# A graph network with two mixture-of-experts layers: straight GpSimd and VectorE programs in the experts stages, z4 kept in SBUF, and a last stage that issues its loads at once

## The edit

In the experts stages the programs of GpSimd and VectorE are written out for all T tiles, with constant semaphore values and with indices read straight from the tables of the route stage, so the index tile and its copies, the waits at the turn boundary and eight small DMAs at the start go away. TensorE, ScalarE and SyncE keep their loops for all turns but the last, which is written out without the work for tiles beyond the last. The route stage makes no spare entries. The normalised x (z4) is kept in SBUF in `layer.rows`, beside the copy in DRAM that the gathers read, and VectorE adds it to x between the tiles of the second experts stage. The last stage has one semaphore for each load, issues the loads of one result on SyncE and of the other on ScalarE without waits, and adds both into x. Left out of the diff below are declarations and the removed bodies that the section above shows.

```diff
--- before.py
+++ after.py
...
@@ -1595,17 +1595,11 @@
                 vec.tensor_tensor(is_low[:, part, :], low_b[:, part].unsqueeze(2).to_broadcast([P, NT, P]),
                                   up_b[:, 0:P].unsqueeze(1).to_broadcast([P, NT, P]), ALU.is_equal).then_inc(hot, 1)
 
-            step(vec.tensor_tensor(at_least[:, 0:T, :], up[:, 0:T].unsqueeze(2).to_broadcast([P, T, X]),
+            step(vec.tensor_tensor(at_least[:, :, :], up[:, 0:T].unsqueeze(2).to_broadcast([P, T, X]),
                                    t[:, 1, :].unsqueeze(1).to_broadcast([P, T, X]), ALU.is_ge))
-            step(vec.memset(tile_f[:, :], 0.0))
-            step(vec.tensor_reduce(tile_f[:, 0:T], at_least[:, 0:T, :], AX.X, ALU.add))
+            step(vec.tensor_reduce(tile_f[:, :], at_least[:, :, :], AX.X, ALU.add))
             step(vec.tensor_scalar(tile_f[:, :], tile_f[:, :], float(X - 1), None, ALU.min))
             step(vec.tensor_copy(in_turn(r.tile_expert), by_stream(tile_f)))
-
-            for at in range(T, T + B, STREAMS):
-                step(vec.tensor_copy(r.tile_expert[:, at:at + STREAMS], r.tile_expert[:, T - STREAMS:T]))
-            vec.memset(r.read_idx[:, T:], 0)
-            vec.memset(r.write_idx[:, T:], 2 * NP)
             vec.wait_ge(listed, 1)
             filled, place_no, is_second, spare = v
 
@@ -1636,7 +1630,7 @@
             last.then_inc(listed, 1)
 
 
-def experts(c, r, name, table, w1, b1, w2, b2, act_func):
+def experts(c, r, name, table, w1, b1, w2, b2, act_func, addend=None):
 
 
 
@@ -1661,16 +1655,14 @@
         down_b = sb("down_b", [P, STREAMS, D])
         hidden = sb("hidden", [P, 2, KF, P])
         result = sb("result", [P, B, D])
-        idx = sb("idx", [P, 2, B], U32)
-        first_sent = sb("first_sent", [1, B])
         arrived = c.sems(name, *(f"arrived{q}" for q in range(B)))
         sent = c.sems(name, *(f"sent{q}" for q in range(B)))
         up_in = c.sems(name, *(f"up_in{s}" for s in range(STREAMS)))
         up_b_in = c.sems(name, *(f"up_b_in{s}" for s in range(STREAMS)))
         down_in = c.sems(name, *(f"down_in{s}" for s in range(STREAMS)))
         down_b_in = c.sems(name, *(f"down_b_in{s}" for s in range(STREAMS)))
-        staged, go, flipped, cols_ready, up, hidden_ready, down, result_ready = c.sems(
-            name, "staged", "go", "flipped", "cols_ready", "up", "hidden_ready", "down", "result_ready")
+        flipped, cols_ready, up, hidden_ready, down, result_ready = c.sems(
+            name, "flipped", "cols_ready", "up", "hidden_ready", "down", "result_ready")
 
         passed = c.sem(f"{name}_passed")
 
@@ -1678,42 +1670,29 @@
         block = own.enter_context(c.nc.Block())
         out = c.dram["expert_out"]
         turns = T // B
+        assert addend is None or NT <= T // 2
         table_w1 = w1.rearrange("e (k p) f -> e p k f", p=P)
         table_w2 = w2.rearrange("e (k p) d -> e p k d", p=P)
         table_b2 = b2.rearrange("e (a d) -> e a d", a=1).to_broadcast([X, P, D])
 
         @block.gpsimd
         def _(pool):
-            def gather(q):
+            def gather(n):
+                q = n % B
                 pool.indirect_dma_start(rows[:, q, :], None, table[:, :],
-                                        bass.IndirectOffsetOnAxis(idx[:, 0, q:q + 1], 0)).then_inc(arrived[q], 16)
-
+                                        bass.IndirectOffsetOnAxis(r.read_idx[:, n:n + 1], 0)).then_inc(arrived[q], 16)
+
+            for n in range(B):
+                gather(n)
+            for n in range(T):
+                if n + B < T:
+                    pool.wait_ge(flipped, n + 1)
+                    gather(n + B)
+                pool.wait_ge(result_ready, n + 3)
+                pool.indirect_dma_start(out[:, :], bass.IndirectOffsetOnAxis(r.write_idx[:, n:n + 1], 0),
+                                        result[:, n % B, :], None).then_inc(sent[n % B], 16)
             for q in range(B):
-
-                pool.dma_start(first_sent[0:1, q:q + 1], c.eps[0:1, 0:1]).then_inc(sent[q], 16)
-            pool.tensor_copy(idx[:, 0, :], r.read_idx[:, 0:B]).then_inc(staged, 1)
-            pool.wait_ge(staged, 1)
-            for q in range(B):
-                gather(q)
-            with pool.Fori(0, turns) as i:
-                for q in range(B):
-                    pool.wait_ge(arrived[q], i * 16 + 16)
-                    pool.wait_ge(sent[q], i * 16 + 16)
-                pool.sem_inc(go, 1)
-                pool.tensor_copy(idx[:, 0, :], r.read_idx[:, bass.ds(i * B + B, B)])
-                pool.tensor_copy(idx[:, 1, :], r.write_idx[:, bass.ds(i * B, B)]).then_inc(staged, 1)
-                pool.wait_ge(staged, i + 2)
-                for q in range(B):
-                    pool.wait_ge(flipped, i * B + (q + 1))
-                    pool.sem_inc(go, 1)
-                    gather(q)
-                    pool.wait_ge(result_ready, i * B + (q + 3))
-                    pool.sem_inc(go, 1)
-                    pool.indirect_dma_start(out[:, :], bass.IndirectOffsetOnAxis(idx[:, 1, q:q + 1], 0),
-                                            result[:, q, :], None).then_inc(sent[q], 16)
-            for q in range(B):
-                pool.wait_ge(sent[q], turns * 16 + 16)
-                pool.wait_ge(arrived[q], turns * 16 + 16)
+                pool.wait_ge(sent[q], turns * 16)
 
         @block.sync
         def _(sp):
@@ -1742,13 +1721,18 @@
                 e = expert(b)
                 for buf, table, arrival in weights_of(b):
                     sp.dma_start(buf, table[e]).then_inc(arrival, 16)
-            with sp.Fori(0, turns) as i:
-                e = [expert(i * B + q) for q in range(B + STREAMS)]
-                for q in range(B):
+
+            def turn(i, ahead):
+                e = [expert(i * B + q) for q in range(ahead + STREAMS)]
+                for q in range(ahead):
                     load(i, q, e[q + STREAMS], e[q])
+
+            with sp.Fori(0, turns - 1) as i:
+                turn(i, B)
+            turn(turns - 1, B - STREAMS)
             for b in range(STREAMS):
                 for _, _, arrival in weights_of(b):
-                    sp.wait_ge(arrival, 16 * (T // STREAMS + 1))
+                    sp.wait_ge(arrival, 16 * (T // STREAMS))
 
         @block.tensor
         def _(pe):
@@ -1774,11 +1758,14 @@
             flip(0, 16, None)
             flip(1, 16, None)
             first(0, 0, 16)
-            with pe.Fori(0, turns) as i:
+
+            def turn(i, more):
                 for q in range(B):
                     b = q % 2
-                    flip(q + 2, i * 16 + (32 if q + 2 >= B else 16), i * B + (q + 1))
-                    first(q + 1, i * B + (q + 1), i * (16 * B // STREAMS) + 16 * ((q + 1) // STREAMS + 1))
+                    if more or q + 2 < B:
+                        flip(q + 2, i * 16 + (32 if q + 2 >= B else 16), i * B + (q + 1))
+                    if more or q + 1 < B:
+                        first(q + 1, i * B + (q + 1), i * (16 * B // STREAMS) + 16 * ((q + 1) // STREAMS + 1))
                     s = q % STREAMS
                     pe.wait_ge(down_in[s], i * (16 * B // STREAMS) + 16 * (q // STREAMS + 1))
                     pe.wait_ge(hidden_ready, i * B + (q + 2))
@@ -1787,6 +1774,10 @@
                         last = pe.matmul(c.bank[4 + b][:, 0:D], hidden[:, b, f, :], down_w[:, s, f, :],
                                          start=(f == 0), stop=(f == KF - 1))
                     last.then_inc(down, 1)
+
+            with pe.Fori(0, turns - 1) as i:
+                turn(i, True)
+            turn(turns - 1, False)
 
         @block.scalar
         def _(act):
@@ -1804,9 +1795,14 @@
 
             act.sem_inc(hidden_ready, 1)
             unit(0, 0, 16)
-            with act.Fori(0, turns) as i:
-                for q in range(B):
+
+            def turn(i, units):
+                for q in range(units):
                     unit(q + 1, i * B + (q + 1), i * (16 * B // STREAMS) + 16 * ((q + 1) // STREAMS + 1))
+
+            with act.Fori(0, turns - 1) as i:
+                turn(i, B)
+            turn(turns - 1, B - 1)
 
         @block.vector
         def _(vec):
@@ -1815,50 +1811,21 @@
             for q in range(2):
                 vec.wait_ge(flipped, q + 1)
                 vec.tensor_copy(cols[:, q, :, :], split_columns(c.bank[q])).then_inc(cols_ready, 1)
-            with vec.Fori(0, turns) as i:
-                for q in range(B):
-                    b = q % 2
-                    vec.wait_ge(flipped, i * B + (q + 3))
-                    vec.wait_ge(up, i * B + (q + 1))
+
+            for n in range(T):
+                b, stream = n % 2, n % STREAMS
+                if n + 2 < T:
+                    vec.wait_ge(flipped, n + 3)
+                    vec.wait_ge(up, n + 1)
                     vec.tensor_copy(cols[:, b, :, :], split_columns(c.bank[b])).then_inc(cols_ready, 1)
-                    vec.wait_ge(sent[q], i * 16 + 16)
-                    s = q % STREAMS
```

(121 more changed lines are left out.)

## What the kernel has to compute

```python
xn = _layernorm(x, axis=-1)
x = x + _L0_gnn_ref(xn, src, dst, ...) + _L0_mix_ref(xn[None], ...)[0]
x = x + _L0_ffn_ref(_layernorm(x, axis=-1)[None], ...)[0]     # 16 experts, 256 -> 512 -> 256, relu
xn = _layernorm(x, axis=-1)
x = x + _L1_gnn_ref(xn, src, dst, ...) + _L1_mix_ref(xn[None], ...)[0]
x = x + _L1_ffn_ref(_layernorm(x, axis=-1)[None], ...)[0]     # 8 experts, 256 -> 256 -> 256, gelu

# _L1_ffn_ref, tokens = layernorm(x), which the kernel calls z4
rw, re = jax.lax.top_k(jax.nn.softmax(tokens @ router_w.T), 2)
rw = rw / jnp.maximum(rw.sum(-1, keepdims=True), 1e-12)
combine = zeros.at[jnp.arange(N)[:, None], re].set(rw)
out = tokens
for e in range(8):
    h = jax.nn.gelu(tokens @ w1[e] + b1[e], approximate=False)
    out = out + combine[:, e:e + 1] * (h @ w2[e] + b2[e])
```

## The kernel as it stood

| what | value |
|---|---|
| time, median of 3 runs | 3218.6 us (3215.93 to 3221.95) |
| the profiled execution | 3221.16 us, span 3219.5 us |
| mean granted TensorE clock | 0.652 of full speed |
| PE busy | 1499.0 us (47%) |
| VectorE (DVE) busy | 1464.0 us (45%) |
| ScalarE (ACT) busy | 506.6 us (16%) |
| GpSimd (POOL) busy | 1982.1 us (62%) |
| eight small DMAs at the start of the second experts stage | 4.17 us of GpSimd |
| last group in the last stage: its last addition ends, the span ends | 3213.46 us, 3219.5 us |
| gathers of the experts stages | 136, 975 ns each |
| scatters of the experts stages | 120, 984 ns each |

### Its profile

One profiled execution on the slowest core, in us unless ns is written; L12 is line 12 of the kernel. 1 busy time (PEld: TensorE's weight loads), 2 busy tenths in 40 slices (PEclk: granted clock), 3 DMA queues, 4 the chain that ended last, 5 costly groups with the idle time before them and its releaser, 6 DMA issues. The chain is left out here.

```text
span 3219.5 us, 31830 instructions
## 1 busy us (share of the span) xinstructions
PE 1499.0 (47%) x6317; PEld 1042.3 (32%) x6317; DVE 1464.0 (45%) x3679; ACT 506.6 (16%) x1358; POOL 1982.1 (62%) x2103
## 2 busy tenths in 40 slices
PE   5537776358993644476766500000572000044770
PEld 4215554347992322233343200000331000034660
DVE  4546666461125355455533443443644444457223
ACT  3002221122224411011122100000310000023220
POOL 1777777605551177777766777776477777740761
PEclk8767887558996676556565555555755555575895
DMA  6666666416435366666655666665466666630436
GB/s 202 220 234 215 208 223 207 149 39 198 146 116 172 115 233 215 217 217 215 217 165 186 208 210 210 209 205 172 128 210 210 209 206 205 211 110 33 143 117 189
DMA packets 234374, 586.95 MB, mean 182 GB/s; under 512 B 54312, under 2 KB 123720, under 8 KB 234312
## 3 DMA queue, kind: packets, MB, share of 16 engines
q0 software_dynamic: 97856, 265.95, 28.3%
q1 hardware_dynamic: 136456, 320.33, 26.6%
HBM read 321.96 MB, written 264.15 MB: 182 GB/s over the span
## 5 line engine op out<-in xcount | busy, mean ns | idle before, releaser
L692 DVE SCALAR_TENSOR_TENSOR walk_state<-walk_state,walk_mark,walk_ring 128x256 f32<-128x256 f32 x1664 | 805.6, 484 | 967.1 <-DMA walk_ring<-a,walk_idx 600.6
L665 POOL DMA_INDIRECT walk_ring<-a,walk_idx x832 | 793.8, 954 | 294.9 <-issue 178.5
L665 POOL DMA_INDIRECT walk_ring<-h,walk_idx x416 | 406.0, 976 | 250.2 <-DVE walk_state L702 123.8
L665 POOL DMA_INDIRECT walk_ring<-support,walk_idx x416 | 405.9, 976 | 188.6 <-issue 96.0
L745 PE MATMUL bank<-ident,walk_state 128*128 128x128 f32 x8 | 2.8, 448 | 792.2 <-DVE walk_state L692 792.2
L745 PEld LDWEIGHTS bank<-ident,walk_state 128*128 128x128 f32 x8 | 1.2, 204 | 794.7 <-DVE walk_state L692 794.0
L1770 PE MATMUL bank<-experts_cols,experts_up_w 128*128 128x128 f32 x1496 | 196.3, 283 | 18.3 <-SPq L1735 10.2
L1770 PEld LDWEIGHTS bank<-experts_cols,experts_up_w 128*128 128x128 f32 x1496 | 184.5, 199 | 20.9 <-issue 18.7
L1787 PE MATMUL bank<-experts_down_w,experts_hidden 128*128 128x256 f32 x736 | 182.1, 385 | 0.0
L1828 DVE TENSOR_TENSOR experts_result<-bank,experts_down_b 128x256 f32<-128x256 f32 x120 | 51.0, 425 | 288.4 <-PE bank L1787 288.4
L1712 POOL DMA_INDIRECT expert_out<-experts_result,experts_idx x120 | 118.1, 984 | 92.9 <-DVE experts_result L1828 68.1
(11 more groups left out here) (403 smaller groups left out, 2662.5 us busy)
## 6 DMA issues: line engine op xcount, KB each, us to landing
state<-walk_state SPq DMA_DIRECT2D x128, 896.0 KB
state<-walk_state SPq DMA_DIRECT2D x128, 768.0 KB
walk_ring<-a,walk_idx POOLq DMA_INDIRECT x832, 2.7
walk_mix_cols<-z_cols SPq DMA_DIRECT2D x20, 640.0 KB, 6.2
experts_up_w<-in_L_ffn_w SPq DMA_DIRECT2D x18, 512.0 KB, 8.2
experts_down_w<-in_L_ffn_w SPq DMA_DIRECT2D x18, 512.0 KB, 4.7
walk_ring<-support,walk_idx POOLq DMA_INDIRECT x416, 2.8
walk_ring<-h,walk_idx POOLq DMA_INDIRECT x416, 2.8
```

What stands on the lines that cost most here:

```text
L665: pool.indirect_dma_start(ring[:, j, :], None, table[:, :], bass.IndirectOffsetOnAxis(idx[:, h, j:j + 1], 0)).then_inc(arrived[j], 16)
L692: vec.scalar_tensor_tensor(out=state[:, j, :], in0=state[:, (j - 1) % RING, :], scalar=mark[:, h, j:j + 1], in1=ring[:, j, :], op0=join, o ...
```

## Measured

Faster: a run takes 1.8% less time than it did.

The changed kernel takes 3161.29 us (median of four runs, 3156.47 to 3166.62) against 3219.84 us before (3215.93 to 3221.95): a ratio of 0.9822, 95% interval 0.9805 to 0.984, or 58.5 us faster (1.8%). The profiled execution is the fastest of the four, 3156.47 us with a span of 3154.7 us.

What follows compares the result with a forecast made beforehand. GpSimd was taken to bound the second experts stage, PE the first, and a load chain the last stage. Savings of 29 + 4 + 1 + 22 = 56 us gave 3163 us, range 3147 to 3182.

Steps and rivals of the forecast that it cites:

- 29 us in the second experts stage: Second experts stage: saving counted from removing turn boundaries (21 us), eight idle gathers (10.3 us) and small start DMAs, not all counting.
- 4 in the first: First experts stage: bound by PE, so only start and tail can gain, 4 us.
- 1 in the route stages: Route stages: the shorter tables give 1 us over both routes.
- 22 in the last stage: Last stage: 56.3 us chain of five rounds becomes 34 us with all loads issued at once, 22 saved.
- GpSimd sets the pace there at 2.57 us per tile: Second experts stage: a gather and a scatter with their gaps cost GpSimd 2.57 us per tile, while PE needs about 2.0.
- the straight program keeps the 0.30 us before each issue: Second experts stage: straight code does not spare GpSimd's 0.30 us gap, since a straight fetch elsewhere shows the same.
- the part of the term that stood for the idle gathers: Second experts stage: removing the last turn's eight idle gathers takes away 10.3 us, within the 29 us term.
- PE sets the pace: First experts stage: PE is the bound, busy 30.00 of 30 us at full clock, with GpSimd at 16.11.
- the prediction's tail: First experts stage: the end of the stage, which together with its start can gain 4 us.
- DVE set the end: Last stage: 5 us to first load, 23.5 us of DVE operations, 6 us before last store ends, 34 us.
- The additions of z4: Second experts stage: the 25 additions fall into idle time of DVE, busy 7.25 of 25 us.
- The slower case of the prediction: Unrolled programs, 120 tiles long: over 0.55 us more per tile in instruction fetches, ending at 3229 us; slower given chance 0.01.

## Afterwards

### Why the prediction was right, and which of its terms were not

The prediction was 3163 us, 56 us faster, as a sum of four terms: 29 us in the second experts stage, 4 in the first, 1 in the route stages, 22 in the last stage. Measured were 3161.3 us and 58.5 us. The four stretches measured 21.8, 9.8, 0.2 and 24.7 us in the two traces, 56.5 us together. So that the sum came within 2 us was in part luck: two misses, 7 us too much and 6 us too little, cancelled.

**The main cause** is GpSimd's program in the two experts stages, 28.7 of 56.5 us, and the new last stage, 23.7 us. With GpSimd's old program alone put back (its loop, the boundary waits, the index tile and copies, the idle gathers and the small DMAs) the kernel took 3194.4 us, where the kernel before took 3223.8 us beside it, and the experts stages (the second and the first) were 21.1 and 7.6 us longer. With the old last stage alone put back it took 3190.3 us, and that stage was 23.7 us longer; that its loads are the reason, and not the third load and the additions that left with them, is the reading of the trace below. By stage lengths these two make 52.4 of the 56.5 us.

**Second experts stage: the pace was right, and its end was missed.** The prediction said that GpSimd sets the pace there at 2.57 us per tile, that the straight program keeps the 0.30 us before each issue, and that boundaries, idle gathers and small DMAs go, of which 29 us count. That holds: eight tiles took 20.5 us in the middle of the changed stage, 2.57 us each. The last scatter ended 181.5 us after the stage's start before and 152.9 us after: 28.6 us earlier. Then a drain of GpSimd, which had been 2.0 us, took 9.2 us, with nothing running and no DMA traffic from 3113 to 3122 us, so that the barrier opened only 21.8 us earlier. That step was missing in the prediction: it took the gain at the last issue for the gain at the barrier. With the eight idle gathers put back the last scatter ended 7.7 us later, but the drain fell to 1.86 us, and the stage grew by only 0.9 us. So the part of the term that stood for the idle gathers, 10.3 us in the prediction, was worth about 1 us to the barrier. Between the pieces the rest divides like this: the boundary waits alone bring back 9.4 us, the small DMAs of the start 3.2 us, the idle gathers 0.9 us, together 13.5 of the 21.1 us of the whole old program. The missing 7.6 us are what the pieces leave out: in the old program a boundary also has two copies and a longer way from them to the next gather, as the timeline of the kernel before shows.

```profile
3136.69 0.19 POOL L1703 COPY experts_idx<-graph_read_idx 128x8 uint32 x1 [2.17 <-DMA expert_out<-experts_result,experts_idx]
3136.82 0.18 POOL L1704 COPY experts_idx<-graph_write_idx 128x8 uint32 x1
...
3137.90 0.99 POOL L1688 DMA_INDIRECT experts_rows<-z,experts_idx  x1 [0.89 <-POOL experts_idx L1704]
```

From the last scatter's issue to the next gather that is 3.4 us (3134.52 to 3137.90): 2.17 us of waiting, two copies to 3137.00 and 0.89 us. Where only the waits were put back the gap was 2.29 us at the same kind of boundary. Over the six inner boundaries the gaps come to 12.8 us above the usual 0.30 us with the waits alone, 18.6 us with GpSimd's whole old program and 19.9 us in the kernel before, so 6 to 7 us more, which is about the missing part. That the copies cause it was worked out from these rows; they were not put back alone.

**First experts stage: the wrong step is "only start and tail can gain: 4 us", as a size.** The place was right: PE sets the pace (30.00 of 30 us before), and boundary waits put back cost only 0.6 us. The start was undersized. Ahead of the first gather stood small DMAs of 4.2 us, so that the gather went out after the first weight loads. The first gather and the first transpose, before and then after:

```profile
727.84 1.04 POOL L1688 DMA_INDIRECT experts_rows<-z,experts_idx  x1 [0.28 <-POOL experts_idx L1694]
...
735.68 1.11 PE L270 MATMUL bank<-ident,experts_rows 128*128 128x128 f32 x4 [17.63 <-DMA experts_rows<-z,experts_idx]
```

```profile
721.26 0.97 POOL L1682 DMA_INDIRECT experts_rows<-z,routes_read_idx  x1 [43.44 <-POOLq L109]
...
725.72 0.69 PE L270 MATMUL bank<-ident,experts_rows 128*128 128x128 f32 x2 [9.20 <-DMA experts_rows<-z,routes_read_idx]
```

Before, the transpose came 12.5 us into the stage, after, 4.5 us in. The gather not only started 4.7 us earlier relative to the stage, its rows were also there 3.5 and not 6.8 us after the end of its issue. With the small DMAs alone put back the stage was 5.5 us longer; with the idle gathers alone, 2.3 us. By VectorE's results the eighth of the stage came 5.5 us earlier after the change (43.3 and not 48.8 us in), and the last eight took 27.6 and not 29.9 us. The second of these is there with GpSimd's old program put back as well, so it belongs to the other engines, whose last turn has no work for tiles beyond the last; the prediction's tail. The Trainium skill's page "DMA: Bandwidth & Descriptors", section "Queues, rings and completion order", says that a DMA engine takes turns between the queues that have work, packet by packet. The trace agrees as far as it goes: over both stages of the changed kernel a gather lands 2.8 us after the start of its issue (the median), and the first one of the kernel before, issued behind the first weight loads, took 7.8 us to the transpose that waited for it. That the loads are the cause is not shown, as they were not moved alone.

**Last stage: right, 22 predicted and 24.7 measured.** The prediction had DVE set the end: 5 us for the first load, 23.5 us of operations, 6 us for the last store. Measured were 6.5 us for the first load, 20.9 us for fifty operations, with five gaps of 0.11 us where the prediction had ten of 0.28 us, and 4.2 us from the last operation to the end of the span. The transfers take nearly as long, as the view of the DMA queues for that stage shows in its row of GB/s over forty slices: about 350 GB/s, engines nearly full, until the stores are done.

```profile
GB/s 10 74 164 264 341 366 354 383 359 346 349 345 349 350 350 346 346 349 350 346 350 345 351 348 348 350 380 386 386 385 386 386 383 388 265 48 350 349 89 0
DMA packets 9841, 9.84 MB, mean 310 GB/s; under 512 B 240, under 2 KB 9840, under 8 KB 9840
```

At 350 GB/s the 9.84 MB are 28 of the 32.5 us, so by this estimate a faster sum on DVE would bring little more here; no run tried it.

**The additions of z4 and the unrolled programs cost nothing that can be seen.** The additions are 25 of 415 ns beside other work of DVE, which is busy 11.4 of 30 us. With GpSimd's old program but the additions and VectorE's straight program in place, the second experts stage was 185.0 us, against 185.7 us before. The slower case of the prediction, that long straight programs would pay over 0.55 us per tile in fetches, does not show: the gap ahead of an issue is 0.30 us before and after. The shorter tables gave 0.2 us where 1 was predicted.

**What stays open.** Why the drain varies. In the experts stages of the changed kernel and its variants it is 0.0816 us for each indirect DMA counted from some point of the stage, and 0.06 us: 9.206 and 9.287 us at 112 and 113 DMAs, 1.856, 2.509, 2.591 and 3.162 us at 120, 128, 129 and 136. The first two fit all DMAs of the stage, the four others the count less 98, with eight unused gathers put early the count less 47 (6.021 us at 120, 7.327 us at 136), and with GpSimd's old program the count less 96 (2.017 us at 120, 3.332 us at 136). It is no rule for every stage: the walks over the edges have 418 indirect DMAs each, and their four drains in the changed kernel are all 1.204 us.

```profile
L618 POOLq DRAIN  x4: 1204/1204/1204, 611.7 to 2826.5; - x4
```

What sets the point from which it counts, and whether the work removed from the drain is paid for elsewhere, no run here shows. The Trainium skill's page "Perfetto Trace Analysis", section "DMA Instruction — SWDGE (GPSIMD)", says that the profiled end of such a DMA is when its descriptors are written, and that GpSimd's cores finish the instruction only later. The trace agrees that an issue is not the transfer (0.98 us against 2.4 us to landing); that the drain is work left behind by the issues is an argument from the slope, not shown. With a single gather added ahead of the last scatter the first stage was 4 us longer (261.1 us); 3.0 of them stood there at its eighth result already (46.3 and not 43.3 us in), long before that gather. So the start of this stage varies by some microseconds without an edit to it. The eighth result came 42.4 to 46.3 us in where the small DMAs are gone (six traces) and 47.6 to 48.8 us in where they are there (three), so that their price is shown, but its size, 5.5 us, is rough, and so are the 2.3 us of the idle gathers.

### What to carry to other kernels

Where an engine sets the pace by issuing indirect DMAs, count its issues and the waits of its loop boundary, since most of such a wait is paid (9.4 of 12.8 us here); but take the gain at the barrier, not at the last issue, because the engine may have something left to drain. Put the gather that starts a pipeline ahead of everything that shares the DMA engines with it: 4.2 us of small DMAs put back before it moved the first transpose by 7 us. And check a sum term by term: this one came out within 2 us with two terms wrong by 6 and 7 us.

### What the runs showed of the hardware

GpSimd's drain at the end of an experts stage grows by 0.0816 us per indirect DMA, counted from some earlier point of the stage (1.856 to 3.162 us at 120 to 136, 9.206 and 9.287 us at 112 and 113), with no DMA traffic meanwhile; it repeats to the nanosecond in kernels that end alike (9206 ns three times). Eight more gathers, 7.7 us of issues, made it 7.35 us shorter in the second experts stage and 0.65 us longer in the first. After a walk of 418 indirect DMAs it is 1.204 us. Straight code with constant waits issues indirect DMAs no faster than a loop with register values: 0.30 us ahead of each in both.
